# Norm rows and scan 0's stores on ScalarE's DMA queue; the sums of squares of two head pairs in one set of TensorE instructions with four column groups

## The diff under test

The sums of squares of two pairs are taken together in the odd turns: `ss_pe` of an even turn only waits, and that of an odd turn issues eight matmuls into four groups of 32 columns, one group for each pair and half of the contraction's two kinds (B and C), where before each turn issued four matmuls into two groups. The squares need two buffers for it, and the square root covers 128 partitions into a tile of its own. The rows move by two transfers in place of one, issued on ScalarE's queue right behind the square root. In scan 0 the stores of the split weights inside the turns are issued on ScalarE's queue too. Calls that are only renamed (`wb_store_sp` to `wb_store`, `th_store_sp` to `th_store`, ahead of the turns, still on SyncE's queue) are left out below.

```diff
@@ -160,7 +160,8 @@
         rot = [sb(f"rot{i}", [P, 4, SEQ]) for i in range(2)]
         tmp = sb("tmp", [P, 4, SEQ])
         ths, nfr = (sb(n, [P, SEQ]) for n in ("ths", "nfr"))
-        sq4 = sb("sq4", [P, 4, SEQ])
+        sq4 = [sb(f"sq4_{i}", [P, 4, SEQ]) for i in range(2)]
+        stdr = sb("stdr", [P, SEQ])
         btr = sb("btr", [P, 2, SEQ])
         x1 = sb("x1", [P, NH, TT, HP])
         rho = sb("rho", [P, NH, TT])
@@ -184,8 +185,6 @@
         neg_a = sb("neg_a", [NH, 1])
         bias = sb("bias", [P, NP, 4])
         norm_w = sb("norm_w", [P, 4])
-        stdr = decay_t[0:36, :, :, :].rearrange("p k q a -> p (k q a)")
-        NORM_ROWS = slice(28, 36)
         rc_in, rc = sb("rc_in", [P, 32]), sb("rc", [P, 32])
 
         dks = [xc[:, i, :] for i in range(2)]
@@ -207,7 +206,7 @@
         oml = tmp[:, 2, TT * NH:].rearrange("p (t n) -> p t n", t=TT)
         dlt = tmp[:, 3, 0:TT * NH].rearrange("p (t n) -> p t n", t=TT)
         coef = tmp[:, 3, TT * NH:].rearrange("p (t n) -> p t n", t=TT)
-        silu_z = [sq4[:, f, :] for f in range(KI)]
+        silu_z = [sq4[0][:, f, :] for f in range(KI)]
         gated = rot[1]
         row_dram = nc.dram_tensor("row_dram", [NP, 2, ROWW], F32, kind="Internal").ap()
         rr_dram = [nc.dram_tensor(f"rr_dram{i}", [8, SEQ], F32, kind="Internal").ap() for i in range(2)]
@@ -954,6 +953,7 @@
             A_act(e, b * NP + 1, 1, [0, 1])
             A_act(e, b * NP + 1, 1, [2, 3])
             R_act(e, b * (NP // 2))
+            R_rows_act(e, b * (NP // 2))
             e.wait_ge(e_p5.sem, e_p5.at(b + 1))
             src = W[2][CL:P, :].rearrange("p (k a q) -> p k q a", k=NC, a=2)
             e.activation(decay_t[CL:P, :, :, :], src, ACT.Copy).then_inc(e_p3.sem, 1)
@@ -1052,12 +1052,12 @@
             else:
                 e.dma_start(th[j % 2][:, :, :].bitcast(F32), pair_of(watt_dram, q)[:, :, BCW:]).then_inc(a_th[j % 2].sem, 16)
 
-        def wb_store_sp(e, q, j):
+        def wb_store(e, q, j):
             e.wait_ge(e_wbs.sem, e_wbs.at(q + 1))
             e.nop(nofuse=True)
             e.dma_start(pair_of(watt_dram, q)[:, :, 0:BCW], wb[j % 2][:, :, :].bitcast(F32)).then_inc(a_wst[j % 2].sem, 16)
 
-        def th_store_sp(e, q, j):
+        def th_store(e, q, j):
             e.wait_ge(e_ths.sem, e_ths.at(q + 1))
             e.nop(nofuse=True)
             e.dma_start(pair_of(watt_dram, q)[:, :, BCW:], th[j % 2][:, :, :].bitcast(F32)).then_inc(a_tst[j % 2].sem, 16)
@@ -1127,7 +1127,6 @@
                     dst = row_dram[:, kp, SEQ + a * (SEQ // 2):SEQ + (a + 1) * (SEQ // 2)]
                     s4 = hrow[r, SEQ:2 * SEQ].rearrange("p (t k c) -> p t k c", t=TT, k=2)
                     e.dma_start(dst.rearrange("q (t c) -> q t c", t=TT), s4[:, :, kp, :]).then_inc(a_roww.sem, 16)
-            R_sp1(e, b * (NP // 2))
             e.wait_ge(a_roww.sem, a_roww.at(8 * (b + 1)))
             e.nop(nofuse=True)
             dt_sp(e, 0, 0)
@@ -1207,15 +1206,19 @@
                 split_matmul(e, of(i)[:, :], [(pair_w(wb[j % 2], i, k), xpair[k]) for k in range(KD)],
                              True, True).then_inc(e_pj.sem, 1)
 
+        half = lambda m: m // 2 if isinstance(m, int) else m >> 1
+
         def ss_pe(e, m, j):
+            e.wait_ge(e_X.sem, e_X.at(4 * (m + 1)))
             if j % 2 == 0:
-                e.wait_ge(e_sr.sem, e_sr.at(m // 2 if isinstance(m, int) else m >> 1))
-            e.wait_ge(e_X.sem, e_X.at(4 * (m + 1)))
+                e.nop(nofuse=True)
+                return
+            e.wait_ge(e_sr.sem, e_sr.at(half(m)))
             for eo in range(2):
-                for ty in range(2):
-                    first = 30 - 28 * (1 - ty) - 2 * (j % 2)
-                    ins = e.matmul(SSB[32 * ty:32 * ty + 32, :], one_hot[:, first:first + 32], sq4[:, 2 * ty + eo, :],
-                                   start=j % 2 == 0 and eo == 0, stop=j % 2 == 1 and eo == 1, skip_group_check=True)
+                for g in range(4):
+                    first = 30 * (g % 2)
+                    ins = e.matmul(SSB[32 * g:32 * g + 32, :], one_hot[:, first:first + 32], sq4[g % 2][:, 2 * (g // 2) + eo, :],
+                                   start=eo == 0, stop=eo == 1, skip_group_check=True)
             ins.then_inc(e_ssm.sem, 1)
 
         def A_act(e, m, j, parts=range(4), of=by_turns):
@@ -1224,27 +1227,28 @@
             for i in parts:
                 e.wait_ge(e_pj.sem, e_pj.at(4 * m + i + 1))
                 e.activation(xbc[j % 4][:, i, :], of(i)[:, :], ACT.Copy, scale=norm_w[:, i:i + 1])
-                e.wait_ge(e_ssm.sem, e_ssm.at(m))
-                e.activation(sq4[:, i, :], of(i)[:, :], ACT.Square).then_inc(e_X.sem, 1)
+                e.wait_ge(e_ssm.sem, e_ssm.at(half(m)))
+                e.activation(sq4[j % 2][:, i, :], of(i)[:, :], ACT.Square).then_inc(e_X.sem, 1)
+
+        e_rc = ev("e_rc")
 
         def R_act(e, gm):
-            e.wait_ge(e_ssm.sem, e_ssm.at(2 * (gm + 1)))
-            e.wait_ge(a_r1.sem, a_r1.at(gm))
-            e.activation(stdr, SSB[0:36, :], ACT.Sqrt, scale=1.0 / NS, bias=eps_nm[0:36, 0:1]).then_inc(e_sr.sem, 1)
+            e.wait_ge(e_ssm.sem, e_ssm.at(gm + 1))
+            e.wait_ge(a_r1.sem, a_r1.at(2 * gm))
+            e.activation(stdr[:, :], SSB[:, :], ACT.Sqrt, scale=1.0 / NS, bias=eps_nm[:, 0:1]).then_inc(e_sr.sem, 1)
+
+        def R_rows_act(e, gm):
+            e.wait_ge(e_sr.sem, e_sr.at(gm + 1))
+            e.nop(nofuse=True)
+            e.wait_ge(e_rc.sem, e_rc.at(gm))
+            e.nop(nofuse=True)
+            for h in range(2):
+                e.dma_start(rc_in[CL * h:CL * h + CL, :], stdr[CL * h + 30:CL * h + 34, :].rearrange("r (c w) -> r c w", w=32)).then_inc(a_r1.sem, 16)
 
         def R_dve(e, gm):
-            e.wait_ge(a_r1.sem, a_r1.at(gm + 1))
+            e.wait_ge(a_r1.sem, a_r1.at(2 * (gm + 1)))
             e.wait_ge(a_r2.sem, a_r2.at(gm))
             e.reciprocal(rc[:, :], rc_in[:, :]).then_inc(e_rc.sem, 1)
-
-        e_rc = ev("e_rc")
-
-        def R_sp1(e, gm):
-            e.wait_ge(e_sr.sem, e_sr.at(gm + 1))
-            e.nop(nofuse=True)
-            e.wait_ge(e_rc.sem, e_rc.at(gm))
-            e.nop(nofuse=True)
-            e.dma_start(rc_in[:, :], stdr[NORM_ROWS, :].rearrange("r (c w) -> r c w", w=32)).then_inc(a_r1.sem, 16)
 
         def R_sp2(e, gm, par):
             e.wait_ge(e_rc.sem, e_rc.at(gm + 1))
@@ -1491,6 +1495,7 @@
                     T_act2(e, n + 1, j + 1)
                 if RG:
                     R_act(e, gm + 1)
+                    R_rows_act(e, gm + 1)
                 if K:
                     K_act(e, p, jp, 0, 0)
                 if last and j >= 2:
@@ -1499,6 +1504,10 @@
                     K_act(e, p, jp, 1, 0 if last and j >= 2 else 1)
                 if A:
                     A_act(e, n + 3, j + 3, [0], behind_transposes)
+                if is_first(b) and not (last and j >= 1):
+                    wb_store(e, q + 3, j + 1)
+                if is_first(b) and not (last and j >= 2):
+                    th_store(e, q + 2, j)
                 if T:
                     XP_act(e, n + 1, j + 1, q + 1)
                 if A:
@@ -1566,10 +1575,6 @@
                 gm = b * (NP // 2) + it * 2 + j // 2
                 if is_first(b) and not last:
                     wb_load_sp(e, b, q + 4, j)
-                if is_first(b) and not (last and j >= 1):
-                    wb_store_sp(e, q + 3, j + 1)
-                if is_first(b) and not (last and j >= 2):
-                    th_store_sp(e, q + 2, j)
                 if not (last and j >= 2):
                     e.wait_ge(e_tu.sem, e_tu.at(n + 1))
                     e.nop(nofuse=True)
@@ -1586,8 +1591,6 @@
                     e.nop(nofuse=True)
                     if not is_first(b):
                         wb_load_sp(e, b, q + 4, j)
-                if RG:
-                    R_sp1(e, gm + 1)
                 if not (last and j >= 2):
                     e.wait_ge(e_D.sem, e_D.at(n + 1))
                     e.nop(nofuse=True)
@@ -1697,7 +1700,7 @@
             ins.then_inc(e_z.sem, 1)
 
         def z_act(e, b, f):
-            e.wait_ge(e_ssm.sem, e_ssm.at((b + 1) * NP))
+            e.wait_ge(e_ssm.sem, e_ssm.at((b + 1) * (NP // 2)))
             e.wait_ge(e_z.sem, e_z.at(KI * b + f + 1))
             e.activation(silu_z[f], XBANK[1][:, :], ACT.Silu).then_inc(e_sz.sem, 1)
```

More of the change, by code:

```diff
@@ L1099, in attn_load_sp @@
             if is_first(b):
-                wb_store_sp(e, 0, 0)
-                th_store_sp(e, 0, 0)
+                wb_store(e, 0, 0)
+                th_store(e, 0, 0)
             wb_load_sp(e, b, 1, 1)
@@ L1107, in early_sp @@
             if is_first(b):
-                wb_store_sp(e, 1, 1)
+                wb_store(e, 1, 1)
                 wb_load_sp(e, b, 2, 0)
-                th_store_sp(e, 1, 1)
-                wb_store_sp(e, 2, 0)
+                th_store(e, 1, 1)
+                wb_store(e, 2, 0)
                 wb_load_sp(e, b, 3, 1)
```

(25 more changed lines are left out.)

## The program it belongs to

```python
def rmsnorm(x, w):
    return x * jax.lax.rsqrt(jnp.mean(x * x, axis=-1, keepdims=True) + EPS) * w
...
Bm = (x @ WB.T).reshape(B_, L, H, N)      # B_=4, L=512, H=64, N=128
Cm = (x @ WC.T).reshape(B_, L, H, N)
Bm = rmsnorm(Bm, Bn_w) + B_bias
Cm = rmsnorm(Cm, Cn_w) + C_bias
...
Bm = rope(Bm, theta_cumsum)
Cm = rope(Cm, theta_cumsum)
```

## Baseline

| | before |
|---|---|
| time, median of 3 | 3291.41 us (3290.05 to 3293.42) |
| the profiled execution's own time | 3294.53 us |
| its span | 3292.7 us |
| PE / DVE / ACT / POOL busy over the span | 85% / 71% / 55% / 46% |

### One profiled run, no edit

The page is one execution under the profiler, slowest core; times in us unless marked ns, Lnnn a source line. Parts: engine busy times, 40 slices in busy tenths (PEclk is TensorE's granted clock), DMA queues, the critical chain, the costliest instruction groups (busy, mean ns, idle before and its releaser), DMA issues.

```text
span 3292.7 us, 83907 instructions
## 1 busy us (share of the span) xinstructions
PE 2782.9 (85%) x28752; PEld 2111.7 (64%) x28752; DVE 2333.0 (71%) x3926; ACT 1818.4 (55%) x3740; POOL 1502.6 (46%) x1354
## 2 busy tenths in 40 slices
PE   4359986898888899999868999998899999659980
PEld 3258874666666667777645777776577777548870
DVE  5333455889898489999855999994799999433364
ACT  1136644666666366667515777762677775136650
POOL 2750354444444445545401666662365666160356
PEclk7579998999999899999979999998999999779995
DMA  9967985555555266565304666552566664467893
GB/s 391 314 209 251 298 261 170 180 177 188 180 185 176 81 180 175 163 178 167 89 1 147 174 187 178 170 147 72 164 177 185 168 175 120 183 212 241 286 290 119
DMA packets 315370, 609.74 MB, mean 185 GB/s; under 512 B 59152, under 2 KB 163728, under 8 KB 314128
## 3 DMA queue, kind: packets, MB, share of 16 engines
q1 hardware_dynamic: 290576, 539.83, 53.3%
q0 software_dynamic: 24576, 67.14, 6.4%
HBM read 446.25 MB, written 159.51 MB: 184 GB/s over the span
## 4 chain that ended last, share of the span: by engine, by line
PE 56%; DVE 12%; issue 8%; POOL 8%; DMA 7%; SPq 4%; ACT 4%; DVEq 0%; ACTq 0%; POOLq 0%
PE bank L64 20%; POOL xd L493 6%; PE bank L1217 5%; PE bank L572 5%; PE bank L1347 4%; PE bank L1411 3%; PE bank L1387 3%; PE bank L1413 3%; DVE tmp L1295 2%; PE bank L1356 2%; PE cs_sn L586 2%; PE bank L563 2%; SPq L1146 2%; DMA xg<-xd 2%; ACT btr L1362 2%
## 5 line engine op out<-in xcount | busy, mean ns | idle before, releaser
L64 PE MATMUL bank<-xh,wb 128*128 128x512 f32 x2048 | 676.5, 411 | 62.1 <-ACT sq L1228 32.2
L64 PEld LDWEIGHTS bank<-xh,wb 128*128 128x128 f32 x2048 | 367.3, 189 | 176.7 <-ACT btr L1362 52.0
L1226 ACT ACTIVATE xbc<-bank,norm_w 128x512 f32<-128x512 f32 x512 | 350.4, 684 | 227.4 <-PE bank L64 221.4
L1303 POOL TENSOR_TENSOR rot<-rot,tmp 128x512 f32<-128x512 f32 x256 | 329.6, 1287 | 246.0 <-DVE tmp L1295 246.0
L64 PE MATMUL bank<-xl,wb 128*128 128x512 f32 x1024 | 406.1, 397 | 0.0
L648 DVE TENSOR_TENSOR hh<-sg,bank 128x96 f32<-128x96 f32 x384 | 97.6, 254 | 381.9 <-ACT sg L622 381.0
L1315 POOL TENSOR_TENSOR sq<-cst,rho 128x512 f32<-128x512 f32 x128 | 133.3, 1042 | 506.2 <-DVE xbc L1271 280.0
L1295 DVE SCALAR_TENSOR_TENSOR rot<-xbc,bias,cs_sn 128x1024 f32<-128x1024 f32 x256 | 325.9, 1273 | 8.9 <-DVE xbc L1271 6.9
L1304 POOL TENSOR_TENSOR rot<-rot,tmp 128x512 f32<-128x512 f32 x256 | 330.1, 1289 | 0.0
L1295 DVE SCALAR_TENSOR_TENSOR tmp<-xbc,bias,cs_sn 128x1024 f32<-128x1024 f32 x256 | 326.3, 1275 | 0.0
L572 PE MATMUL bank<-wgu,xgT 128*128 (+1 forms) x1536 | 319.9, 332 | 0.0
(11 more groups left out here) (293 smaller groups left out, 5830.4 us busy)
## 6 DMA issues: line engine op xcount, KB each, us to landing
wb<-watt_dram SPq DMA_DIRECT2D x96, 1024.0 KB, 7.8
rr_bc<-rr_dram SPq DMA_DIRECT2D x128, 512.0 KB, 5.9
yd<-ys SPq DMA_DIRECT2D x96, 512.0 KB, 4.0
wd<-w_down SPq DMA_DIRECT2D x384, 96.0 KB
watt_dram<-wb SPq DMA_DIRECT2D x32, 1024.0 KB, 5.9
dt_bc<-row_dram SPq DMA_DIRECT2D x256, 128.0 KB, 5.1
al_bc<-row_dram SPq DMA_DIRECT2D x256, 128.0 KB, 3.5
xd<-xg SPq DMA_DIRECT2D x12, 2048.0 KB, 24.0
```

The lines of the kernel that those rows point to most:

```text
L64: ins = e.matmul(dst, a, m, start=start and c == 0, stop=stop and c == n - 1, skip_group_check=not (start and stop))
L1226: e.activation(xbc[j % 4][:, i, :], of(i)[:, :], ACT.Copy, scale=norm_w[:, i:i + 1])
L1303: e.tensor_tensor(R[:, 2 * ty, :], R[:, 2 * ty, :], tmp[:, 2 * ty + 1, :], ALU.subtract)
```

## Forecast, written ahead of the run

TensorE was taken to set the pace, VectorE close behind. About 1.0 us per two turns, 16 times in each of scans 1 to 3 (48 us), plus about 24 us in scan 0, gave 3219 us, range 3190 to 3262 us.

## Measured

Change in run time: +0.56%.

The changed kernel takes 3315.23 us (median of 10 runs, 3306.35 to 3327.57), the kernel before beside it 3296.4 us (10 runs, 3290.05 to 3306.34). The ratio is 1.0056, with a 95% interval from 1.0041 to 1.0071: slower by 0.4 to 0.7%, where a gain of 2.2% was forecast. The profiled execution of the changed kernel took 3326.33 us, with a span of 3324.5 us.

A forecast was written before the change was run, and what follows sets the result against it.

The forecast's parts named there:

- The gain that was forecast for the sums: Scans' turns: TensorE loses about 1.8 us of work per two turns, of which 0.9 us reaches the end.
- scans 1 to 3 at 48 us less: Scans 1 to 3: about 1.0 us saved per two turns, 16 times in each scan, 48 us.
- Four groups run together, a set for two pairs takes about 2.0 us.: TensorE's sums: four column groups side by side take about 2.0 us for both pairs; one set before took 1.91 us.
- Half of that reaches the end, about 1.0 us in two turns, as Y then waits for VectorE's state scan.: Even turn: Y starts 0.9 us earlier, not 1.9, removing VectorE's 0.85 us wait for the theta projection.
- The issues' extra time on ScalarE falls in its idle time before the copies, at little cost.: ScalarE's turns: extra time of square root and DMA issues falls in idle time before the transposes' copies, at little cost.
- Rows issued right behind the square root come earlier and take away 0.21 us.: VectorE's wait for the norm rows: issuing them right behind the square root may take away 0.21 us more.
- Scan 0 gains about 24 us.: Scan 0: moving stores and rows off SyncE's queue removes most of VectorE's 34.9 us wait, some of ScalarE's 28.9; about 24 us.
- The strongest way to the other side: Turns: groups don't overlap, a set takes 3.8 us, ScalarE is held by issues; about 3320 us; slower had chance 0.07.

## Afterwards

### Why the prediction was wrong

The main cause of the slowdown is the norm rows' way through ScalarE's queue. The gain that was forecast for the sums, and that should have outweighed it, did not come either. With sums as before and rows and stores on ScalarE's queue the kernel took 1.0076 [1.0059, 1.0093] of its time before: scans 1 to 3 took 46 us more, scan 0 took 23 less. With the sums in four groups and the rows back on SyncE's queue it took 0.9994 [0.9984, 1.0004]: 14 us more in scans 1 to 3, 12 less in scan 0. The forecast had scans 1 to 3 at 48 us less, and in the changed kernel they took 46 us more. Of these 94 us, 32 went away with the rows back on SyncE's queue; the other 62 stayed, with the sums in four groups.

What became of the sums' saving shows in pairs of turns (an odd turn and the even one behind it) in the middle of scans 1 to 3, with the rows on SyncE's queue. In 20 of 39 pairs VectorE waited under 0.3 us for the rows and TensorE's clock did not fall: they took 28.00 us, and pairs with as short a wait took 28.94 before. There the saving is real, and of the size that was forecast. All 39 pairs took 29.37 us, and 28.98 before. Two things took it back:

- The wait for the rows came onto the path. Before, pairs in which VectorE waited 0.3 to 1 us for them took 28.93 us, no longer than those with hardly a wait. With TensorE's set gone, pairs with over 1 us took 29.40 us without any fall of the clock, 1.40 us more than the undisturbed ones.
- The clock fell behind them. In 16 of 39 pairs TensorE's idle time ahead of Y was followed by half clock, and the second turn took 14.86 us, not 13.16; the first turn of these pairs had already been 1.19 us longer. Over all pairs that is 0.70 us for the half clock and 0.49 us for the late first turns.

In the changed kernel both grew. VectorE's wait for the rows was 1.25 us in a pair, and 0.43 before; the clock fell in 17 pairs, all with such a wait of over 1 us; the copies came later besides. A pair took 30.12 us, about 0.75 of it for half clock. This split is read from the traces: no run had the sums in four groups and the rows always on time, so how much each of the two would cost alone is not shown. Scans 1 to 3 lost 46 us in the trace, scan 0 gained 21, and what lies between the scans' turns is 7 us longer in that one execution; the timed medians differ by 19 us.

Point by point:

- *Four groups run together, a set for two pairs takes about 2.0 us.* Right: sixteen instructions take 1.92 us, where eight took 1.91, and the sums keep TensorE busy 123.1 us in all, not 250.3.
- *Half of that reaches the end, about 1.0 us in two turns, as Y then waits for VectorE's state scan.* The size was right in undisturbed pairs: 0.94 us. Two terms beside it were put at nothing, and this step failed by them. First, once TensorE waits for VectorE, VectorE's own waits for the rows lengthen the turn; the forecast went by one turn with a wait of 0.21 us, where the mean of 39 was 0.43 and the longest 1.49. Second, the idle time ahead of Y was taken as free: TensorE waited there 29 times for 34.7 us in 78 turns, and not 3 times for 0.8 us, and in 16 of 17 cases its clock fell from 2.4 to 1.2 GHz right behind such a wait. That made 108 us at half clock in scans 1 to 3, where there had been 8. With the rows back on SyncE's queue it was still 96 us. The Trainium skill, in TensorE: Matmul & The Clock Gate, section "A second HAM failure mode: psum-queue depth-cycling", tells of a bf16 kernel in which TensorE's short idle times between groups of matmuls, frequent as they are, make the clock swing between its two levels; the trace here agrees in kind, with falls behind waits of 0.73 to 2.36 us.
- *The issues' extra time on ScalarE falls in its idle time before the copies, at little cost.* This is the step that turned the sign. ScalarE's idle time there is real, but it ends when the transposes are done, and the square root, behind a table load of 1.28 us, already ends just then. ScalarE in an odd turn of the kernel before:

```profile
1431.03 0.68 ACT L1233 ACTIVATE decay_t<-bank,eps_nm 36x512 f32<-36x512 f32 x1
1432.16 1.08 ACT L1362 ACTIVATE btr<-bank 128x512 f32<-128x512 f32 x2 [0.45 <-PE bank L1356]
```

The copies begin 0.45 us after the square root. Two issues of 0.55 us do not fit into 0.45 us, and what TensorE does next waits for these copies: up to 1.5 us in an odd turn, where it was at most 0.3. Two issues of the same rows to an unread DRAM tensor, added to the kernel before, made it slower by 0.62% [0.37, 0.86]; putting the rows' issues behind the copies, with the old sums, brought 1.0076 down to 0.9997 [0.9981, 1.0013].
- *Rows issued right behind the square root come earlier and take away 0.21 us.* Wrong in sign. By the packet records of scans 1 to 3 the rows landed a median of 4.4 us after their issue on ScalarE's queue, against 3.5 us from SyncE's before and 3.1 us with the same two transfers on SyncE's; the first packet came 2.6 us after the issue and not 1.3. The queue alone is not the reason: issued on ScalarE's queue behind the copies, they landed after 3.6 us. VectorE's wait for them rose from 5.2 to 15.2 us in scan 2. When the issue no longer held up the copies, the old sums still took 24 us more in scans 1 to 3 than before, with a wait of 20.1 us for the rows in scan 2. That this remainder is the rows' is argued from the wait and was not isolated. The Trainium skill says in DMA: Bandwidth & Descriptors, section "Issuing engines are not separate DMA queues", that transfers issued from different engines share the same DMA engines and interleave. The trace agrees so far that in one turn, with a load of 1 MB issued 2.3 us ahead of them, the rows took 6.4 us on their own queue.
- *Scan 0 gains about 24 us.* Right: 21 us, with VectorE's wait of 34.9 us for the rows gone and ScalarE's for theta's weights down from 28.9 to at most 3.1 us. It gained this though half clock rose there from 39 to 81 us, which the forecast did not have.
- *The strongest way to the other side: the groups do not overlap, while ScalarE is held by its issues; about 3320 us.* The second half of it came true without the first, and that was enough. That its time lies near the measured 3315 us is chance, as its main term, a set of 3.8 us, did not occur. The clock was not in the sum at all, though the trace of before showed it at 1.00 through scans 2 and 3 and TensorE busy for 423 of 440 us there, so that it could only fall.

Filling the even turns with four unread matmuls was no cure. It took the half-clock time from 108 to 32 us, and from 96 to 52 us with the rows on SyncE's queue, but two turns took 29.96 and 29.29 us, where they had taken 30.12 and 29.37. In the second case undisturbed pairs rose from 28.00 to 28.42 us, so the filler has a cost of its own, and these two runs neither show nor refute that the half clock cost 0.7 us.

What stays open: how much of scan 0's gain belongs to the stores and how much to the rows (with the stores alone moved, beside the new sums, it was 12 us of 21), how much the rows' later landing costs by itself, and what the sums in four groups would bring if the rows were always on time.

### What to carry to other kernels

On the engine that sets the pace, work taken away where the next step waits for another engine becomes idle time; count it as a gain only as far as the other engine is early. From there on that other engine sets the pace, so look at all of its waits over many turns, not at one turn: some cost nothing so far only because they were hidden. Look also whether the clock was at its full level while that engine hardly ever stopped. An issue on a compute engine's queue is an instruction of that engine: before moving a transfer there, look at what comes next in its order and how long ahead of its need it is done, not at the engine's busy share. Two parts of a change that are right on their own grounds should be timed apart; here one brought nothing, and the other, with its gain in scan 0 counted, cost 0.8%.

### What the runs showed of the hardware

- TensorE's granted clock fell from 2.4 to 1.2 GHz behind idle times of 0.73 to 2.36 us ahead of Y in the changed kernel, and stayed there for 3.4 or 6.8 us; 13 of the 29 idle times at that place, of up to 1.66 us, had no fall behind them. Waits of about 1.2 us for the transposes' copies in each odd turn, with sums in each turn, brought no fall in 78 turns.
- Four column groups of fp32 matmuls with 128 rows, 32 columns and 512 moving columns each took the same 1.92 us for sixteen instructions that two groups took for eight (1.91 us).
- An issue on ScalarE's queue took a median of 0.55 us for eight KB to 64 partitions of SBUF and 0.29 us for the same bytes to DRAM.
